# A decoder layer on eight cores: 31 dummy matmuls taken out of the middle of TensorE's program

## The chip, the cores and the metric

The kernel runs on all 8 NeuronCores of one Trainium2 chip. Each core does its own 256 rows of the input and no core waits for another. The metric is the device time in microseconds (us) of the slowest core; a time is the median of several runs. Engines are named as the profile names them: PE is TensorE's matmul pipe, PEld its weight loads, DVE is VectorE, ACT is ScalarE, POOL is GpSimd, SP issues the transfers.

## The reference, cut to what matters

One decoder layer in float32 on x of shape (32, 64, 256), flattened to 2048 rows. Three blocks, each followed by a layer normalisation of x plus the block's result:

```python
# block 1: retrieval attention, 8 heads of 128, memory of 256 entries, 3 steps
Q = layernorm(hidden, g_state, b_state) @ Wq.T
mn = layernorm(memory, g_mem, b_mem);  K, V = mn @ Wk.T, mn @ Wv.T
xi = Q
for _ in range(3):
    scores = einsum('bhsd,hnd->bhsn', xi, K) * beta
    w = entmax15(scores)              # clip(x/2 - tau, 0)^2, tau such that each row sums to 1
    xi = einsum('bhsn,hnd->bhsd', w, V)
out = xi @ Wo.T
# block 2: latent cross attention, 16 heads, context of 64 entries of width 64, rotary tables, softmax
# block 3: x @ (weight * scale[:, None]).T + bias
```

Matmuls with an array called idle, whose products nobody reads, are no part of it.

## The kernel before, in words

**Tiling.** A core has 256 rows, two tiles (0 and 1) of 128 rows. Block 1 runs as four threads called 0, 1, 2 and 3: a thread is one tile and one half of the heads (two pairs of heads, called k; threads 0 and 2 are tile 0 and tile 0's other heads, 1 and 3 those of tile 1). In each of three steps a thread does: scores (PE, two heads to one bank of 512 columns); top (DVE, the 8 largest of a row) and a bound from them; spread (ACT, scores into SBUF); three evaluations of the entmax threshold, each of which is resid (ACT or DVE, clip), moments (DVE, L768, statistics of the clipped rows) and solve (small operations, DVE in the first evaluation, POOL in the other two, which end in neg_u at L981); weights (DVE at L760 for three pairs of four, ACT for the last); turn (PE, four transposes by the identity, L1123); square (ACT, L668, out of the bank); xi (PE, L1136, eight instructions per pair); move_xi (ACT, L672). Later threads t and u do the projections, block 2 and block 3 for the two tiles. A thread p prepares weights: PE jobs numbered 0 to 25, each moved out of its bank by ACT or DVE (L515). Of these, jobs 10 to 13 are v (L1282), 14 is kv_t (L1287), 15, 16, 18 and 19 are b (L1322), 17 and 20 are r (L1296), 21 is m (L1304), 22 to 25 are a (L1313).

**What sets the order.** The table TURNS has one string per engine: the n-th letter says which thread has the n-th turn on that engine. So each engine's order is fixed, and an instruction waits on semaphores for its operands, its bank and its loads. All work behind a waiting instruction on the same engine waits too.

**The dummies.** The table WARM gives for a turn of PE a number of dummy matmuls. The function keep_warm puts them into PE's program after the wait for the bank and before the turn's own matmuls (of those that wait for operands, some only wait behind the dummies). A dummy multiplies the 128x128 array idle with itself into the bank that the turn will overwrite. Each float32 matmul is two instructions of PE in the trace, so 48 dummies are 96 rows.

```python
def keep_warm(bank, c, what):
    if plan.fast:
        for _ in range(WARM.get((c, what[0], what[1], what[3]), 0)):
            matmul(banks[:, bank, 0:P], idle[:, :], idle[:, :], start=True, stop=True)
```

A key of WARM is the thread, the stage, the step (for p the job's number) and the pair.

Of the kernel before, what the change touches and what calls it, by code (L numbers as in the profile page):

```python
# [101 lines left out]
class Plan:  # L102
# [133 lines left out]


WARM = {
    ("p", "prep", 0, 0): 14, ("p", "prep", 24, 0): 14, ("0", "turn", 1, 0): 4, ("p", "prep", 16, 0): 1,
    ("p", "prep", 12, 0): 8, ("p", "prep", 1, 0): 3, ("2", "xi", 0, 2): 1, ("1", "turn", 0, 1): 2,  # L240
    ("0", "scores", 1, 0): 1,
}


# [1206 lines left out]
```

## Time and profile before

| | |
|---|---|
| median of 3 runs | 163.92 us (163.85 to 166.25) |
| profiled execution, its own time | 164.06 us |
| its span, slowest core (core 2) | 162.4 us |
| spans, cores 0 to 7 | 161.1, 162.1, 162.4, 162.1, 160.8, 162.4, 161.7, 161.7 us |
| mean granted clock, cores 0 to 7 | 0.975, 0.988, 0.973, 0.985, 0.987, 0.972, 0.987, 0.987 |
| busy, core 2 | PE 142.3 us (88%), PEld 119.4 (73%), DVE 127.1 (78%), ACT 95.4 (59%), POOL 67.7 (42%) |

The span is from a core's first to its last instruction; the time of an execution is 1.6 us longer. Busy shares are averages over stages. The granted clock is 1.00 at 2.4 GHz and 0.50 at 1.2 GHz. In the slices of the page the engines and the clock of core 2 stand like this, each digit a tenth of a slice of 4 us:

```profile
PE   6998999939999799879899999889899989979910
DVE  0932699999999999998999999976747862975670
ACT  3132346589788868898998878588575541222000
POOL 2300505375676704677645276654443430021120
PEclk9999999996999999999999999999999999999985
```

### The profile page before, as it was taken

How to read it: one execution, taken by the hardware profiler on the slowest of the kernel's cores; microseconds unless marked ns; L12 is line 12 of the kernel's file. 1: busy time of each engine (PE TensorE's matmuls, PEld its weight loads, DVE VectorE, ACT ScalarE, POOL GpSimd, SP SyncE). 2: the span in 40 equal slices, each digit the busy share in tenths (PEclk: the TensorE clock that was granted, in tenths of full speed). 3: DMA queues.
4: the chain of work that ended last, by engine and by line, in shares of the span. 5: the costliest groups of instructions: out<-in, count | busy, mean ns of one | idle time of the engine just before them, and what ended most of it. 6: DMA issues, size and time to landing. Idle time of an engine off the chain costs nothing.

```text
span 162.4 us, 3523 instructions; the slowest of 8 cores (160.8 to 162.4 us)
## 1 busy us (share of the span) xinstructions
PE 142.3 (88%) x1071; PEld 119.4 (73%) x1071; DVE 127.1 (78%) x428; ACT 95.4 (59%) x221; POOL 67.7 (42%) x303
## 2 busy tenths in 40 slices
PE   6998999939999799879899999889899989979910
PEld 6986886726797579677699899779798958857700
DVE  0932699999999999998999999976747862975670
ACT  3132346589788868898998878588575541222000
POOL 2300505375676704677645276654443430021120
PEclk9999999996999999999999999999999999999985
DMA  3787954930699600000000700000000000000001
GB/s 116 178 163 308 254 135 91 262 103 0 240 278 299 222 4 0 0 4 2 0 0 14 242 10 0 0 4 0 0 2 4 0 0 4 0 0 6 2 31 48
DMA packets 3384, 12.29 MB, mean 76 GB/s; under 512 B 384, under 2 KB 1152, under 8 KB 2432
## 3 DMA queue, kind: packets, MB, share of 16 engines
q1 hardware_dynamic: 3360, 12.00, 26.1%
q8 instruction: 11, 0.18, 0.4%
q14 instruction: 13, 0.11, 0.2%
HBM read 11.74 MB, written 0.26 MB: 74 GB/s over the span
## 4 chain that ended last, share of the span: by engine, by line
DVE 39%; PE 29%; POOL 13%; issue 7%; DMA 6%; SPq 2%; ACT 1%; DVEq 0%; POOLq 0%
DVE moments L768 16%; DVE resid L760 6%; DMA wq<-wq_dram 6%; DVE top L736 5%; PE banks L1174 5%; PE banks L1136 3%; PE banks L1208 2%; PE banks L1276 2%; PE banks L1123 2%; PE banks L1114 2%; PE banks L1221 2%; PE banks L1322 2%; POOL sq_mean L959 2%; PE banks L1296 2%; POOL step_over L966 2%
## 5 line engine op out<-in xcount | busy, mean ns | idle before, releaser
L768 DVE BATCH_NORM_STATS2 moments<-resid 128x6 f32<-128x512 f32 x72 | 48.0, 691 | 0.1
L659 ACT ACTIVATE resid<-resid,neg_u 128x256 f32<-128x256 f32 x84 | 36.9, 503 | 13.0 <-DVE neg_u L812 6.6
L1136 PE MATMUL banks<-weights_t,v 128*128 128x128 f32 x192 | 24.6, 278 | 1.4 <-ACT weights_t L668 1.4
L1136 PEld LDWEIGHTS banks<-weights_t,v 128*128 128x128 f32 x192 | 22.9, 192 | 2.8 <-ACT weights_t L668 2.6
L652 ACT ACTIVATE resid<-banks,neg_low 128x256 f32<-128x256 f32 x48 | 19.2, 472 | 5.3 <-DVE neg_low L754 5.1
L736 DVE MAX8 top<-banks 128x8 f32<-128x256 f32 x48 | 17.8, 418 | 3.7 <-PE banks L1114 3.4
L760 DVE TENSOR_SCALAR resid<-resid,neg_u 128x256 f32<-128x256 f32 x60 | 17.6, 347 | 0.9 <-POOL neg_u L981 0.8
L1123 PE MATMUL banks<-consts,resid 128*128 128x128 f32 x96 | 14.6, 280 | 3.9 <-DVE resid L760 3.6
L1099 PE MATMUL banks<-idle 128*128 128x128 f32 x96 | 15.2, 318 | 1.7 <-POOL idle L1006 1.4
L668 ACT ACTIVATE weights_t<-banks 128x512 f32<-128x512 f32 x24 | 13.9, 596 | 4.4 <-PE banks L1123 4.2
L1099 PEld LDWEIGHTS banks<-idle 128*128 128x128 f32 x96 | 14.2, 229 | 3.1 <-issue 3.0
L1123 PEld LDWEIGHTS banks<-consts,resid 128*128 128x128 f32 x96 | 10.5, 141 | 8.0 <-DVE resid L760 6.6
L1114 PE MATMUL banks<-k_t,xi_t 128*128 128x256 f32 x64 | 16.0, 387 | 0.1
L959 POOL TENSOR_SCALAR sq_mean<-moments 128x4 f32<-128x4 f32 x24 | 6.6, 274 | 17.2 <-DVE moments L768 16.2
L1114 PEld LDWEIGHTS banks<-k_t,xi_t 128*128 128x128 f32 x64 | 11.1, 190 | 2.5 <-ACT xi_t L672 1.2
L672 ACT ACTIVATE xi_t<-banks 128x256 f32<-128x256 f32 x24 | 9.2, 382 | 3.5 <-PE banks L1136 3.5
L1276 PE MATMUL banks<-x_t,wq 128*128 128x256 f32 x32 | 7.7, 384 | 0.8 <-DMA wq<-wq_dram 0.8
L995 POOL TENSOR_TENSOR root_guess<-row_var,minus_half 128x1 f32<-128x1 f32 x6 | 3.3, 556 | 11.8 <-DVE half_var L863 11.8
L1000 POOL TENSOR_TENSOR resid<-resid,row_inv 128x512 f32<-128x512 f32 x2 | 2.1, 1042 | 14.5 <-DVE row_inv L890 14.5
L1114 PE MATMUL banks<-k_t,q_t 128*128 128x256 f32 x32 | 7.8, 384 | 0.3 <-issue 0.3
L1154 PE MATMUL banks<-wo,xi_t 128*128 128x256 f32 x32 | 7.9, 379 | 0.0
L1174 PE MATMUL banks<-row_t,latent_q 128*128 128x128 f32 x64 | 7.6, 277 | 0.0
(142 smaller groups left out, 259.0 us busy)
## 6 DMA issues: line engine op xcount, KB each, us to landing
xwo<-xwo_dram SPq DMA_DIRECT2D x2, 1024.0 KB, 6.4
xwq<-xwq_dram SPq DMA_DIRECT2D x2, 1024.0 KB, 8.8
kcq<-kcq_dram SPq DMA_DIRECT2D x2, 768.0 KB, 8.2
wo<-wo_dram SPq DMA_DIRECT2D x1, 1024.0 KB, 12.6
wqr<-wqr_dram SPq DMA_DIRECT2D x1, 768.0 KB, 5.8
wq<-wq_dram SPq DMA_DIRECT2D x2, 256.0 KB, 6.9
wq<-wq_dram SPq DMA_DIRECT2D x1, 512.0 KB, 10.0
wv<-wv_dram SPq DMA_DIRECT2D x1, 512.0 KB, 10.8
```

What stands on the lines that cost most here:

```text
L652: ins_ = nc.scalar.activation(by_head(resid0, j)[:, h, :], bank[:, h % 2, :], ACT.Relu, bias=neg_low[:, j, h:h + 1])._wait_ge(w.bound_step ...
L659: ins_ = nc.scalar.activation(by_head(resid, j)[:, h, :], by_head(resid0, j)[:, h, :], ACT.Relu, bias=neg_u[:, j, h:h + 1])._wait_ge(*found)
L668: nc.scalar.activation(weights_t[:, j, 2 * k:2 * k + 2, :], halves(slots[str(n), ("turn", s, 0, k)]), ACT.Square)._wait_ge(w.weights_turne ...
L736: ins_ = nc.vector.max(top[:, j, h, :], bank[:, h % 2, :])._wait_ge(w.scores_ready[n], pair_count(s, k))
L760: ins_ = nc.vector.tensor_scalar(by_head(resid, j)[:, h, :], by_head(resid0, j)[:, h, :], neg_u[:, j, h:h + 1], 0.0, ALU.add, ALU.max)._wa ...
L768: ins_ = nc.vector.bn_stats(moments[:, j, 2 * k:2 * k + 2, :].rearrange("p h m -> p (h m)"), r.rearrange("p h n -> p n h"))._wait_ge(there ...
L1099: matmul(banks[:, bank, 0:P], idle[:, :], idle[:, :], start=True, stop=True)
L1114: ins_ = matmul(halves(bank)[:, h % 2, :], query, k_t[:, h, :], start=True, stop=True)
L1123: ins_ = transpose(quarters(bank)[:, 2 * (h % 2) + t, :], by_head(resid, j)[:, h, P * t:P * (t + 1)], ident)
L1136: ins_ = matmul(quarters(bank)[:, h % 2, :], v[:, t, P * h:P * (h + 1)], weights_t[:, j, h, P * t:P * (t + 1)], start=(t == 0), stop=(t == ...
L1174: ins_ = matmul(chunks(j)[:, g, :], latent_q[:, t, P * g:P * (g + 1)], row_t[:, j, t, :], start=(t == 0), stop=(t == CT - 1))
L1276: ins_ = matmul(halves(number)[:, h, :], wq[:, i, t, P * h:P * (h + 1)], x_t[:, t, :], start=(t == 0), stop=(t == CT - 1))
```

## The change

The table WARM keeps its two entries for jobs 0 and 1, at the head of the program (14 and 3 dummies), and loses the other seven, which hold 31. Nothing else is changed; later lines of the file have numbers that are lower by two.

```diff
 WARM = {
-    ("p", "prep", 0, 0): 14, ("p", "prep", 24, 0): 14, ("0", "turn", 1, 0): 4, ("p", "prep", 16, 0): 1,
-    ("p", "prep", 12, 0): 8, ("p", "prep", 1, 0): 3, ("2", "xi", 0, 2): 1, ("1", "turn", 0, 1): 2,
-    ("0", "scores", 1, 0): 1,
+    ("p", "prep", 0, 0): 14, ("p", "prep", 1, 0): 3,
 }
```

PE's program around jobs 11 to 17, before (a row is the line, the operation, what it writes and reads, and how many in a row; idle is the dummies' array):

```order
L1282 MATMUL banks<-wv,mem_t 128x512
L1099 MATMUL banks<-idle 128x128 x8
L1282 MATMUL banks<-wv,mem_t 128x512 x2
L1287 MATMUL banks<-consts,kv_diag 128x128 x4
L1322 MATMUL banks<-xwo,kckv 64x256 x4
L1099 MATMUL banks<-idle 128x128
L1322 MATMUL banks<-xwo,kckv 64x256 x4
L1296 MATMUL banks<-kcq,wqr 64x128 x16
L1123 MATMUL banks<-consts,resid 128x128 x8
L1099 MATMUL banks<-idle 128x128
L1136 MATMUL banks<-weights_t,v 128x128 x8
```

And now:

```order
L1280 MATMUL banks<-wv,mem_t 128x512 x3
L1285 MATMUL banks<-consts,kv_diag 128x128 x4
L1320 MATMUL banks<-xwo,kckv 64x256 x8
L1294 MATMUL banks<-kcq,wqr 64x128 x16
L1121 MATMUL banks<-consts,resid 128x128 x8
L1134 MATMUL banks<-weights_t,v 128x128 x8
```

Jobs 12 to 14 follow job 11 at once, and two single dummies are gone from before job 16 and before thread 2's xi.

PE's program around jobs 24 and 25 (L1313), in the last step of threads 1 and 0, before:

```order
L1136 MATMUL banks<-weights_t,v 128x128 x8
L1114 MATMUL banks<-k_t,xi_t 128x256 x4
L1099 MATMUL banks<-idle 128x128 x14
L1313 MATMUL banks<-wk,xwq 128x64 x16
L1123 MATMUL banks<-consts,resid 128x128 x8
L1136 MATMUL banks<-weights_t,v 128x128 x8
```

And now:

```order
L1134 MATMUL banks<-weights_t,v 128x128 x8
L1112 MATMUL banks<-k_t,xi_t 128x256 x4
L1311 MATMUL banks<-wk,xwq 128x64 x16
L1121 MATMUL banks<-consts,resid 128x128 x8
L1134 MATMUL banks<-weights_t,v 128x128 x8
```

The sixteen matmuls of jobs 24 and 25 follow thread 1's scores at once. Between m (job 21, L1304) and thread 0's turn of step 1 four dummies are gone in the same way. The orders of DVE, ACT, POOL and SP are row for row those of before.

## Rows read from the trace of the kernel before

**Rows 1.** Cores: span and mean granted clock of each.

```profile
core 0: 161.1 us, clock 0.975
core 1: 162.1 us, clock 0.988
core 2: 162.4 us, clock 0.973
...
core 4: 160.8 us, clock 0.987
```

**Rows 2.** Page: chain by engine; dummies' count | busy, mean ns | idle.

```profile
DVE 39%; PE 29%; POOL 13%; issue 7%; DMA 6%; SPq 2%; ACT 1%; DVEq 0%; POOLq 0%
...
L1099 PE MATMUL banks<-idle 128*128 128x128 f32 x96 | 15.2, 318 | 1.7 <-POOL idle L1006 1.4
```

**Rows 3.** Timeline, PE, core 2, jobs 12 to 16: start, us, instructions [idle before].

```profile
29.52 1.95 PE L1099 MATMUL banks<-idle 128*128 128x128 f32 x16
31.31 1.88 PE L1282 MATMUL banks<-wv,mem_t 128*128 128x512 f32 x4
...
36.19 1.08 PE L1322 MATMUL banks<-xwo,kckv 128*64 128x256 f32 x8 [2.57 <-DVE v L515]
...
37.63 1.97 PE L1322 MATMUL banks<-xwo,kckv 128*64 128x256 f32 x8
```

**Rows 4.** Timeline, PE, core 1: job 16 at the clock granted there.

```profile
37.73 1.08 PE L1322 MATMUL banks<-xwo,kckv 128*64 128x256 f32 x8
```

**Rows 5.** Stretch of core 2: length, engines' busy (x count), PEclk, DMA.

```profile
37.60:41.00 3.40, 3.40 (x25) 2.59 (x26) 3.30 (x11) 3.21 (x9) 1.91 (x10) 0.50 0.02 5
```

**Rows 6.** Stretch of core 5 from its last matmul's end, columns alike.

```profile
154.90:161.70 6.80, 0.00 (x0) 0.00 (x0) 2.71 (x11) 0.00 (x0) 0.55 (x1) 0.64 0.16 46
```

**Rows 7.** The same stretch of core 6.

```profile
154.55:161.65 7.10, 0.00 (x0) 0.00 (x0) 2.71 (x11) 0.00 (x0) 0.55 (x1) 0.71 0.14 45
```

**Rows 8.** Timeline, PE, core 2, other dummies and thread 0's turn.

```profile
43.68 0.46 PE L1099 MATMUL banks<-idle 128*128 128x128 f32 x2 [0.33 <-ACT weights_t L668]
...
63.27 0.71 PE L1099 MATMUL banks<-idle 128*128 128x128 f32 x4
...
70.71 1.16 PE L1099 MATMUL banks<-idle 128*128 128x128 f32 x8
72.83 1.18 PE L1123 MATMUL banks<-consts,resid 128*128 128x128 f32 x8 [0.96 <-DVE resid L760]
```

**Rows 9.** Timeline, DVE, core 2: top of two threads.

```profile
47.27 1.63 DVE L736 MAX8 top<-banks 128x8 f32<-128x256 f32 x4
...
79.06 1.41 DVE L736 MAX8 top<-banks 128x8 f32<-128x256 f32 x4
```

**Rows 10.** Timeline, ACT, core 2: thread 1's square in step 0.

```profile
65.23 0.61 ACT L668 ACTIVATE weights_t<-banks 128x512 f32<-128x512 f32 x1
```

**Rows 11.** Timeline, PE, core 2, around jobs 24 and 25.

```profile
96.47 3.29 PE L1099 MATMUL banks<-idle 128*128 128x128 f32 x28
99.60 3.68 PE L1313 MATMUL banks<-wk,xwq 128*128 128x64 f32 x32
103.65 0.66 PE L1123 MATMUL banks<-consts,resid 128*128 128x128 f32 x4 [0.37 <-DVE resid L760]
...
105.21 2.07 PE L1136 MATMUL banks<-weights_t,v 128*128 128x128 f32 x16
```

**Rows 12.** Timeline, ACT, core 2, behind thread 0's xi.

```profile
107.31 0.38 ACT L672 ACTIVATE xi_t<-banks 128x256 f32<-128x256 f32 x1 [0.55 <-PE banks L1136]
...
108.41 1.71 ACT L659 ACTIVATE resid<-resid,neg_u 128x256 f32<-128x256 f32 x4 [0.22 <-POOL neg_u L981]
```

**Rows 13.** Timeline, DVE, core 2, thread 1's last moments and what follows POOL.

```profile
109.59 1.30 DVE L768 BATCH_NORM_STATS2 moments<-resid 128x6 f32<-128x512 f32 x2
...
113.00 0.18 DVE L774 RECIPROCAL step_inv<-step_den 128x4 f32<-128x4 f32 x1 [1.38 <-POOL step_den L975]
```

**Rows 14.** Timeline, POOL, core 2, thread 1's last solve.

```profile
110.98 0.23 POOL L959 TENSOR_SCALAR sq_mean<-moments 128x4 f32<-128x4 f32 x1 [2.16 <-DVE moments L768]
```

## The prediction, made before the result was known

> **What bounds the kernel now.** I read the listing of the cores first, then the chain of waits, then the timelines of PE, DVE, ACT and POOL where dummies stand. The chain is DVE for 39% of the span and PE for 29%, POOL 13% [rows 2]: an attention thread goes DVE, POOL, DVE, PE, ACT in turn, and four threads share the engines. No one engine is the bound, so a change on PE costs or gains only where PE's product is waited for. All dummies together are 96 rows of 15.2 us [rows 2]; the 31 that go are 62 rows, and of the chain two singles are a part (43.68, 0.46 us, is one).
>
> The second thing to see is the clock. Cores 0 and 2 have a mean granted clock of 0.975 and 0.973, cores 1 and 4 of 0.988 and 0.987 [rows 1]; core 5, at 0.972, belongs to the first kind, cores 3, 6 and 7 to the second. On core 2 the difference is one stretch, 37.6 to 41.0 us, at 0.50, the 1.2 GHz level [rows 5]. It stands behind PE's longest gap in the middle, 2.57 us until 36.19 [rows 3], which all eight cores have: three fell behind it, five did not. At the end of the program PE is idle for good: the mean of 0.64 over 6.80 us on core 5 means that the clock held for 6.80 x (2 x 0.64 - 1) = 1.9 us after the last matmul, and on core 6 7.10 x (2 x 0.71 - 1) = 3.0 us [rows 6, 7]; those are the shortest and the longest of the eight. So idle time of 1.9 us can bring the clock down, and none outlasted 3.0 us.
>
> **The change, part by part.** PE loses 31 dummies in seven places; the orders of the other engines stay, and nothing is added. The question at each place is whether PE's next work could start earlier, and how long PE is then idle.
>
> *Eight before job 12.* They occupy PE from 29.52 to 31.31, 1.79 us; then come jobs 12 to 14, then the gap until 36.19, ended by DVE's copy of job 11's v [rows 3]. DVE's order is fixed, so the copy does not move. Jobs 12 to 14 come 1.79 us earlier, which ACT, busy then, does not use, and the gap grows to 2.57 + 1.79 = 4.36 us. That is longer than any end that held its clock, so I expect the low level on all eight cores, from the moment PE resumes or before. What does a low stretch cost here? Cores 0 and 2 against 1 and 4: mean spans of 161.75 and 161.45, so 0.3 us [rows 1]. In it the eight rows of a job b take 1.97 us where core 1 needs 1.08 [rows 3, 4]. After the change jobs 15 and 16 would both be low: twice 0.9 us instead of once, less the single dummy between them. Against 0.3 us that core 2 pays already, I take **+0.1 us** (0 to +0.9, a second b at the low level with nothing hidden).
>
> *One before thread 2's xi.* Dummy and xi wait for the same square; the dummy takes 0.46 us of PE behind it, and the time passes through ACT and thread 2's scores to DVE's top [rows 8]. DVE does four tops in 1.63 us there and in 1.41 where nothing is late [rows 9]. I take **-0.2 us** (0 to -0.46).
>
> *Two before thread 1's turn, single ones before job 16 and thread 0's scores.* The two take 0.71 us [rows 8], but the square that reads the turn starts at 65.23 with no idle time before it [rows 10]: ACT is the late one. The scores wait for a move by ACT that is later than the dummy. **0** (0 to -0.7).
>
> *Four before thread 0's turn of step 1.* The turn starts at 72.83 because of DVE's resid; PE has been idle for 0.96 us [rows 8]. Without dummies it is idle from 70.71 to 72.83, 2.1 us: between the 1.9 us of core 5's end and the gap of 2.57 us after which three of eight fell. Half a chance of a low stretch. A stretch of 3.4 us at 1.97 for 1.08 loses 3.4 x (1 - 1.08 / 1.97) = 1.5 us of PE's work; of thread 0's next tops, which stand at 79.06 [rows 9], I estimate at most 0.3 us late, since PE is waited for there only by the third. **+0.1 us** (0 to +1.5).
>
> *Fourteen before job 24.* They run from 96.47 to 99.60, and jobs 24 and 25 take 3.68 us behind them; then PE waits until 103.65 for DVE's resid [rows 11]. Nobody needs the two jobs before the queries much later, so their earlier start gains nothing. They end at 96.47 + 3.68 = 100.15, and PE is idle for 3.5 us where it was idle for 0.37. That is longer than the 3.0 us which the clock held at most: a low stretch on every core, beginning between about 102 us (1.9 after 100.15, as on core 5 at the end) and 105 (1.4 after PE resumes, as on core 2 at 37.6 [rows 3, 5]). Under it lie thread 0's turn and its xi at 105.21, 16 rows in 2.07 us [rows 11]. Here PE is waited for: ACT's move at 107.31 had been idle 0.55 us for xi, and behind it in ACT's order comes the resid at 108.41, idle only 0.22 us for POOL [rows 12]. That resid feeds the second of thread 1's moments, which DVE begins half-way from 109.59, at 110.24 [rows 13], while ACT is done at 110.12: another 0.1 us of slack. Behind the moments POOL has been idle for 2.16 us [rows 14], and DVE then waits 1.38 us for POOL [rows 13], so what reaches the moments reaches the chain. A low stretch that covers the whole xi delays it by 1.5 us; 1.5 - 0.22 - 0.12 = 1.2 us arrive. One that lies early, on the turns with their waits, delays by nothing. The slowest of eight cores counts, and they stand at different points of it, so I take **+0.9 us** (0 to +1.5).
>
> Sum: 0.1 - 0.2 + 0 + 0.1 + 0.9 = +0.9 us. On the profiled execution, 164.06 us with a span of 162.4, that is 164.96; it ran 0.14 us above the median of 163.92. On the median: **164.8 us**.
>
> One rule speaks against this change: the Trainium skill, "TensorE: Matmul & The Clock Gate", in "Why this matters for your kernels", advises to leave no long idle gap between bursts of matmuls, lest the clock go back to half rate. The rows agree in kind: gaps alone separate cores 0 and 2 from 1 and 4 [rows 1, 5]. Read as a rule about throughput it would charge each fall in full, and the sum would be that of the third rival; the rows charge 0.3 us for the one fall that this kernel shows.
>
> **The rivals.**
>
> *Covered.* The low stretches come and cost nothing, as the one of core 2 nearly does, because xi has more slack than I found or the stretch falls on the waits. For it: 0.3 us between cores 0, 2 and 1, 4 is no more than their other differences. Against it: ACT idle for xi [rows 12]. The time: 163.92 - 0.2 + 0.1 + 0.1 = 163.9 us.
>
> *Faster: PE was in the way.* The dummies in front of ready work (0.46 us at 43.68, 0.71 at 63.27 [rows 8]) come off the chain in full, and low stretches cost nothing: 163.92 - 0.7 = 163.2 us, with both counted to the extent that they do not hide behind each other. It decides if ACT's order has slack at 65.23, and there it shows none. All seven places at their full length would be far more, but the two long ones end in waits for DVE.
>
> *Slower in full.* Every low stretch loses its PE work to the chain: 1.5 us behind jobs 24 and 25, 1.5 at thread 0's turn and 0.6 more at jobs 15 to 17 than now, 3.6 us: 167.5. It decides if xi, scores and tops stand in the chain at both places; at 72.83 the waits are DVE's and speak against it, and the 0.3 us speaks against it at 36.19.
>
> That the change would not do what it says is excluded: in PE's order only the rows of idle are missing.
>
> **How the numbers follow.** My forecast, a delay of 0.4 to 1.6 us: 0.50. Covered: 0.25. Faster: 0.12. Slower in full or nearly so: 0.13. The time is that of the likeliest, 164.8. The range takes in the covered case and most of the faster one, and reaches up through the bounds of the largest term to the lower part of the third rival: 163.3 to 166.5. It leaves out about half of the faster case (0.06) and two thirds of the slow one (0.09). Two per cent, about what a measurement of this kernel can tell from no change, are 3.3 us: below 160.6 there is nothing but an error in my reading (0.02), above 167.2 lies part of the slow case (0.06), and 0.92 are left within.
>
> **What would show it.** In the profile after: a PE gap of about 4.4 us before job 15 and of about 3.5 us before thread 0's last turn; the mean granted clock near 0.96 on all eight cores, with low stretches after both gaps; ACT's move of thread 0's last xi later by up to 1.5 us, and the resid, thread 1's moments and POOL's solve behind it later by some 0.9 us, with the final operations shifted alike; thread 2's xi at 43.7 instead of 44.0 us. Wrong would be: no low stretch behind the 3.5 us gap; a xi as late as said with the moments where they were; or a first low stretch that moves thread 2's first turn by a microsecond.

## The result, and the profile after

The changed kernel takes 166.48 us (median), the kernel before 164.2 us beside it on the same chip: a ratio of 1.0134, with a 95% interval of 1.0115 to 1.0152, that is 2.2 us slower. The ratio leaves out executions in which one die ran slower at a lower clock. The forecast was 0.9 us slower, so 1.3 us of it were not foreseen (the time forecast, 164.8, also went out from 163.92 for the kernel before, which beside the change took 0.3 us more). The profiled execution took 166.07 us, 2.0 more than that of before.

Spans and clocks, in the listing of the cores:

```profile
core 0: 162.4 us, clock 0.956
...
core 4: 164.4 us, clock 0.926
```

All eight clocks lie between 0.926 and 0.958 now; before they were 0.972 to 0.988 [rows 1]. Where, the clock row of the page's slices of core 4 shows; under it stand the chain's shares by engine and the group of the moments (its last numbers: busy and mean ns, then idle before and what ended it):

```profile
PEclk9999999965999999975999999569999999999995
...
PE 46%; DVE 31%; POOL 10%; issue 6%; ACT 4%; DVEq 0%; POOLq 0%
...
L766 DVE BATCH_NORM_STATS2 moments<-resid 128x6 f32<-128x512 f32 x72 | 48.3, 692 | 2.4 <-ACT resid L657 2.2
```

The clock dips three times, at about 35, 74 and 105 us. The chain runs over PE for 46% of the span where it was 29%, and over DVE for 31% where it was 39% [rows 2]. DVE has waited 2.2 us for ACT's resid ahead of moments; this group's whole idle time was 0.1 us before:

```profile
L768 DVE BATCH_NORM_STATS2 moments<-resid 128x6 f32<-128x512 f32 x72 | 48.0, 691 | 0.1
```

The three dips stand behind three gaps of PE. On core 4, timeline of PE (start, us, instructions, idle before):

```profile
35.58 3.68 PE L1320 MATMUL banks<-xwo,kckv 128*64 128x256 f32 x16 [4.26 <-DVE v L513]
...
72.51 1.97 PE L1121 MATMUL banks<-consts,resid 128*128 128x128 f32 x8 [2.07 <-DVE resid L758]
74.41 3.76 PE L1134 MATMUL banks<-weights_t,v 128*128 128x128 f32 x16
...
104.89 2.18 PE L1121 MATMUL banks<-consts,resid 128*128 128x128 f32 x8 [3.50 <-DVE resid L758]
```

and the clock in the stretches around them (length, busy time of PE, PEld, DVE, ACT and POOL, PEclk, DMA):

```profile
34.27:41.09 6.82, 5.51 (x36) 4.28 (x38) 6.59 (x26) 6.08 (x16) 3.97 (x20) 0.50 0.12 29
71.81:78.64 6.83, 6.13 (x26) 5.75 (x27) 5.71 (x21) 4.82 (x13) 4.51 (x23) 0.50 0.00 1
102.53:109.36 6.83, 4.47 (x20) 4.04 (x21) 6.06 (x25) 3.83 (x9) 4.66 (x23) 0.50 0.00 0
```

The gaps are 4.26, 2.07 and 3.50 us, where they were 2.57, 0.96 and 0.37 [rows 3, 8, 11]. Thread 0's turn of step 1 takes 1.97 us instead of 1.18 [rows 8]. I call the places A (before job 15), E (thread 0's turn of step 1) and F (thread 0's last turn). All eight cores have a stretch at 0.50, the 1.2 GHz level, at all three; each lasts 3.4 or 6.8 us.

What that costs can be read on DVE, whose order is the same in all kernels here. I laid the 428 instructions of DVE of a core beside those of before (median of its eight cores), both counted from the copy of v that ends gap A. In before all eight cores then agree within 0.2 us to the end, cores 0, 2 and 5 with their low stretch at A too. In the changed kernel DVE falls behind at the three places and nowhere else by more than 0.15 us:

| place | gap before, after (us) | cores low before, after | DVE later behind it: stretch of 3.4 us | of 6.8 us |
|---|---|---|---|---|
| A | 2.57, 4.26 | 3, 8 | -0.07 to 0.05 | 0.03, 0.29 |
| E | 0.96, 2.07 | 0, 8 | 0.48 to 0.84 | 1.40, 1.54 |
| F | 0.37, 3.50 | 0, 8 | 0.58 to 0.79 | 1.02 to 1.14 |

Core 4 has the dear case each time: 0.29 + 1.54 + 1.12 = 2.95 us, and its last DVE instruction is 2.96 us late. It was among the earliest cores before (160.8 us [rows 1]), which is why the slowest span has grown by 2.0 only, though that of core 4 has grown by 3.6. (I read before and after on one chip; the experiments ran on three others, each kernel beside the kernel before on its own chip, and ratios are given against that.)

How the delay arrives at F is seen on core 4. Timeline of ACT there:

```profile
110.07 0.38 ACT L670 ACTIVATE xi_t<-banks 128x256 f32<-128x256 f32 x1 [0.81 <-PE banks L1134]
...
110.83 1.70 ACT L657 ACTIVATE resid<-resid,neg_u 128x256 f32<-128x256 f32 x4
```

The timeline of DVE, where thread 1's moments stand:

```profile
110.83 0.71 DVE L766 BATCH_NORM_STATS2 moments<-resid 128x6 f32<-128x512 f32 x1
112.56 0.71 DVE L766 BATCH_NORM_STATS2 moments<-resid 128x6 f32<-128x512 f32 x1 [1.02 <-ACT resid L657]
...
115.38 0.18 DVE L772 RECIPROCAL step_inv<-step_den 128x4 f32<-128x4 f32 x1 [1.38 <-POOL step_den L973]
```

And POOL's first operation behind them:

```profile
113.35 0.23 POOL L957 TENSOR_SCALAR sq_mean<-moments 128x4 f32<-128x4 f32 x1 [3.29 <-DVE moments L766]
```

ACT's move waits 0.81 us for xi where it waited 0.55, its resid follows without a pause where it had 0.22 of idle time [rows 12], and the second moments, which had followed the first at once, wait 1.02 us. POOL's idle time grows from 2.16 to 3.29 us [rows 14], and DVE's wait for POOL behind it stays 1.38 [rows 13]. This is the path that the prediction names.

At E the chain of waits of core 4 (start, us, what) runs through four pieces of PE and then through ACT:

```profile
72.51 1.97 PE banks L1121 x8
74.48 3.68 PE banks L1134 x16
78.16 2.02 PE banks L1112 x8
80.19 0.45 PE banks L1121 x4
...
80.66 1.09 ACT weights_t L666 x2
81.75 0.80 ACT resid L657 x2
```

In DVE's timeline of the same core it is idle twice there:

```profile
77.70 0.70 DVE L766 BATCH_NORM_STATS2 moments<-resid 128x6 f32<-128x512 f32 x1 [0.58 <-ACT resid L657]
...
79.44 1.55 DVE L734 MAX8 top<-banks 128x8 f32<-128x256 f32 x4
...
82.57 0.70 DVE L766 BATCH_NORM_STATS2 moments<-resid 128x6 f32<-128x512 f32 x1 [0.61 <-ACT resid L657]
```

Before, on the same core, both of these moments followed at once:

```profile
76.54 0.69 DVE L768 BATCH_NORM_STATS2 moments<-resid 128x6 f32<-128x512 f32 x1
...
80.59 0.69 DVE L768 BATCH_NORM_STATS2 moments<-resid 128x6 f32<-128x512 f32 x1
```

Thread 0's tops, the ones that the prediction looked at, are hardly slowed: 1.55 us instead of 1.41 [rows 9]. The 0.58 us before them is a resid of thread 3 that stands on ACT behind the late moves of xi, and the 0.61 behind them a resid that stands behind squares of the next turn, late on PE. Together 0.58 + 0.14 + 0.61 = 1.33 of the 1.54 us; the rest is in small pieces.

### The profile page after: what moved, and what is told of

It reads as the page before. It is cut to its first block, busy times and chain, and to the rows that moved or that the text cites. A ratio compares the mean times of both kernels' runs of the same rounds, so it can differ in the third digit from the quotient of the medians.

```text
span 164.4 us, 3399 instructions; the slowest of 8 cores (162.4 to 164.4 us)
## 1 busy us (share of the span) xinstructions
PE 139.4 (85%) x1009; PEld 117.8 (72%) x1009; DVE 128.0 (78%) x428; ACT 95.6 (58%) x221; POOL 67.5 (41%) x303
## 4 chain that ended last, share of the span: by engine, by line
PE 46%; DVE 31%; POOL 10%; issue 6%; ACT 4%; DVEq 0%; POOLq 0%
DVE moments L766 13%; PE banks L1134 7%; PE banks L1112 5%; PE banks L1172 4%; PE banks L1121 4%; PE banks L1274 4%; PE banks L1097 4%; DVE top L734 4%; DVE resid L758 4%; PE banks L1206 2%; PE banks L1320 2%; PE banks L1219 2%; PE banks L1265 2%; PE banks L1294 2%; ACT resid L657 1%
## 5 line engine op out<-in xcount | busy, mean ns | idle before, releaser
L1134 PE MATMUL banks<-weights_t,v 128*128 128x128 f32 x192 | 27.3, 299 | 1.9 <-ACT weights_t L666 1.8
L1134 PEld LDWEIGHTS banks<-weights_t,v 128*128 128x128 f32 x192 | 25.6, 212 | 3.6 <-ACT weights_t L666 3.4
L1121 PE MATMUL banks<-consts,resid 128*128 128x128 f32 x96 | 15.9, 304 | 7.2 <-DVE resid L758 7.1
L1121 PEld LDWEIGHTS banks<-consts,resid 128*128 128x128 f32 x96 | 12.0, 154 | 10.6 <-DVE resid L758 9.4
L1320 PE MATMUL banks<-xwo,kckv 128*64 128x256 f32 x32 | 5.8, 515 | 4.3 <-DVE v L513 4.3
L1097 PE MATMUL banks<-idle 128*128 128x128 f32 x34 | 6.8, 387 | 1.4 <-POOL idle L1004 1.4
L1112 PEld LDWEIGHTS banks<-k_t,q_t 128*128 128x128 f32 x32 | 5.8, 190 | 2.5 <-issue 1.9
```

The costliest lines, as they stand in the source:

```text
L1112: ins_ = matmul(halves(bank)[:, h % 2, :], query, k_t[:, h, :], start=True, stop=True)
L1121: ins_ = transpose(quarters(bank)[:, 2 * (h % 2) + t, :], by_head(resid, j)[:, h, P * t:P * (t + 1)], ident)
L1134: ins_ = matmul(quarters(bank)[:, h % 2, :], v[:, t, P * h:P * (h + 1)], weights_t[:, j, h, P * t:P * (t + 1)], start=(t == 0), stop=(t == ...
```

## The experiments

### Which of the places it is

Four kernels put dummies back into the changed one. Diffs are against the changed kernel's table. First E's four alone:

```diff
-    ("p", "prep", 0, 0): 14, ("p", "prep", 1, 0): 3,
+    ("p", "prep", 0, 0): 14, ("p", "prep", 1, 0): 3, ("0", "turn", 1, 0): 4,
```

> The change with one entry put back: four dummies before thread 0's turn of step 1; the gap of 3.5 us before thread 0's last turn stays. Theory 'clock': each long gap of PE is followed by a low stretch, which delays a move by ACT and then DVE. Then no low stretch near 72 us, DVE no later than before the change at 81 us, and the whole delay comes at 104 to 111 us: 0.6 to 1.1 us by core. Time 164.9 to 165.4 against 164.2 before and 166.5 with all 31 gone. Rival 'first gap': most of the 2.2 us comes from the 4.4 us gap at 31 to 36 us; then this run stays at 166 or above. Rival 'early jobs': the four dummies matter only by what they hold back, nothing stands behind them here but the turn that waits anyway, so putting them back changes nothing: 166.5.

Measured: 167.83 us, ratio 1.011 (1.0087 to 1.0133). No core is low at E, and DVE is late there by nothing (at most 0.04 us). At F all eight are low for 6.8 us, and DVE is 1.02 to 1.64 us later. So what E costs hangs on its four dummies, and F alone can cost more than my bound of 1.5 us. A costs more here than on the first chip: core 4, whose span is the longest, has a stretch of 6.8 us there and is 1.07 us late behind it, before F adds 1.02.

F's fourteen alone:

```diff
-    ("p", "prep", 0, 0): 14, ("p", "prep", 1, 0): 3,
+    ("p", "prep", 0, 0): 14, ("p", "prep", 1, 0): 3, ("p", "prep", 24, 0): 14,
```

> The change with the other entry put back: fourteen dummies before job 24; the 2.1 us gap before thread 0's turn of step 1 stays. Theory 'clock': low stretches near 72 to 78 us on all or most cores, DVE later by 0.5 us where such a stretch lasts 3.4 us and by 1.5 us where two follow each other, nothing added at 104 to 111 us. Time 164.9 to 165.9. Rival 'first gap': 166 or above, with the delay already there at 60 us.

Measured: 166.27 us, ratio 1.0004 (0.9981 to 1.0028). F is undisturbed on all cores. E is low on all eight, DVE 0.45 to 0.85 us later behind 3.4 us and 1.52 and 1.66 behind 6.8. By that the kernel should be slower by a microsecond; the time says no, and that is taken up under "A gain at the end".

Both:

```diff
-    ("p", "prep", 0, 0): 14, ("p", "prep", 1, 0): 3,
+    ("p", "prep", 0, 0): 14, ("p", "prep", 1, 0): 3, ("0", "turn", 1, 0): 4, ("p", "prep", 24, 0): 14,
```

> Both entries put back, the eight before job 12 and the five single or double dummies stay out. Theory 'clock': the first gap alone costs 0 to 0.3 us on DVE, since PE has slack up to 42 us; time 164.0 to 164.5, the same as before the change. Rival 'first gap': 165.5 or above. Rival 'PE was in the way', by which the single dummies delayed ready work: 163.6 or below.

Measured: 165.07 us, ratio 0.995 (0.9926 to 0.9974). No low stretch and no delay at E and F. The loss is theirs: against this kernel, on the same chip, opening E again costs 1.2 us (166.27) and opening F 2.8 (167.83). The two add up to more than the change lost on the first chip; the stretches at F are all the long ones here, and the end of the program, taken up below, has a part in it. That the kernel even beats the one before is taken up at the end.

E's four, and F's fourteen put behind jobs 24 and 25 instead of ahead of them:

```diff
-    ("p", "prep", 0, 0): 14, ("p", "prep", 1, 0): 3,
+    ("p", "prep", 0, 0): 14, ("p", "prep", 1, 0): 3, ("0", "turn", 1, 0): 4, ("0", "turn", 2, 0): 14,
```

> As the run before, but the fourteen dummies stand behind jobs 24 and 25 instead of ahead of them, directly before thread 0's last turn: the two jobs start early as in the change, the gap behind them is filled. Theory 'clock': no low stretch at 102 to 109 us, and the time of the run with both entries put back, within 0.4 us. Rival 'early jobs', by which the two jobs and their copies disturb other work when they come 3.1 us earlier: DVE late by 0.6 us or more at 111 us with the clock at 1.00, 165.0 or above.

Measured: 165.07 us, ratio 0.9939 (0.9917 to 0.9961). On core 3, the timeline of PE:

```profile
96.51 3.68 PE L1311 MATMUL banks<-wk,xwq 128*128 128x64 f32 x32
100.03 3.34 PE L1097 MATMUL banks<-idle 128*128 128x128 f32 x28
103.70 0.66 PE L1121 MATMUL banks<-consts,resid 128*128 128x128 f32 x4 [0.32 <-DVE resid L758]
```

The granted clock is 1.00 from 100 to 112 us. The jobs now come as early as in the changed kernel, and nothing is lost: what hurt at F was the idle time in front of the turn, not the early jobs. Dummies behind the jobs do as well as dummies ahead of them.

### Controls, and the rest of the change

The kernel before once more, with nothing but a comment added, and the changed kernel once more, both on a second chip of the experiments:

> The kernel before, run as an experiment, so that there is a profile of it from the same chip as the runs beside it. On the first experiments' chip all cores were granted 0.81 of full clock from about 15 or 20 to 34 or 38 us, which the first profile of before does not show. Every theory: ratio 1.000 within 0.003. Theory 'eight dummies lengthen the 0.81 stretch' (to explain why the run with both entries put back was 0.5 per cent faster than before there): the 0.81 stretch ends later here than in the run beside it without the eight, at 38 us or after. Theory 'single dummies': it ends at the same point.

Measured: 165.85 us, ratio 0.9997 (0.9976 to 1.0019). The control is level. The stretch at 0.81 ends at 31.6 to 35.1 us here and at 31.6 to 37.1 without the eight dummies (below): they do not make it end later.

> The change as it is, on the same chip as the other three. Additive costs by place (theory 'clock', from the runs before: 0.9 us for the 2.1 us gap, 2.7 us for the 3.5 us gap, less 0.8 us for what the rest gives back there): 1.013 to 1.018. If the two gaps are not additive, because a core that is late at the first has its second low stretch elsewhere, 1.011 or less.

Measured: 167.78 us, ratio 1.0094 (1.0068 to 1.012). Seven cores are low at E (DVE 0.45 to 0.73 us late, 1.47 behind 6.8 us), all eight at F (0.63 to 0.75, and 1.08 to 1.46). At A two cores are 1.05 us late. The prices of the first chip of the experiments had made me expect 1.013 or more if they add; on DVE they do add (core 7: 0.16, 1.47 and 1.08 us, 2.70 at its last instruction), but five of the eight stretches at F are the short ones here. Core 4 is the one that did not fall at E. Its timeline of PE there:

```profile
73.79 1.18 PE L1121 MATMUL banks<-consts,resid 128*128 128x128 f32 x8 [2.08 <-DVE resid L758]
```

its clock over this turn and what follows:

```profile
73.79:79.50 5.71, 5.39 (x32) 4.05 (x32) 5.12 (x19) 5.05 (x12) 4.17 (x21) 1.00 0.01 1
```

The same turn on core 6 of the kernel with F's fourteen back, which did fall:

```profile
75.18 1.97 PE L1121 MATMUL banks<-consts,resid 128*128 128x128 f32 x8 [2.15 <-DVE resid L758]
```

and the clock over it:

```profile
75.18:80.60 5.42, 5.42 (x24) 5.12 (x25) 4.29 (x16) 3.67 (x9) 3.82 (x20) 0.50 0.00 2
```

The same instructions behind nearly the same gap (2.08 and 2.15 us), once at 1.00 and once at 0.50. DVE of core 4 is 0.02 us late behind it, that of core 6 1.52 us. It is the clock that costs, not the missing dummies and not the gap.

Only the eight of A out, all others kept:

```diff
-    ("p", "prep", 0, 0): 14, ("p", "prep", 1, 0): 3,
+    ("p", "prep", 0, 0): 14, ("p", "prep", 1, 0): 3, ("0", "turn", 1, 0): 4, ("p", "prep", 24, 0): 14, ("p", "prep", 16, 0): 1, ("2", "xi", 0, 2): 1, ("1", "turn", 0, 1): 2, ("0", "scores", 1, 0): 1,
```

> The kernel before without the eight dummies before job 12, all others kept. Theory 'clock' with slack at 31 to 42 us: DVE late by 0 to 0.3 us at 53 us on cores whose low stretch lasts 3.4 us, 0.3 to 1.1 us where it goes on behind 42 us. In time 0.998 to 1.004 if the chip grants full clock before; 0.994 to 0.997 if it grants 0.81 there and the eight dummies lengthened that.

Measured: 166.37 us, ratio 1.0016 (0.9996 to 1.0035). Seven of eight cores are low at A. A stretch of 3.4 us costs DVE 0 to 0.15 us there, the one of 6.8 us 1.21.

Only the single and double ones out:

```diff
-    ("p", "prep", 0, 0): 14, ("p", "prep", 1, 0): 3,
+    ("p", "prep", 0, 0): 14, ("p", "prep", 1, 0): 3, ("0", "turn", 1, 0): 4, ("p", "prep", 24, 0): 14, ("p", "prep", 12, 0): 8,
```

> The kernel before without the single and double dummies (before job 16, thread 2's first xi, thread 1's first turn, thread 0's second scores), the three long rows kept. By the prediction's term for thread 2's xi: 0.2 us faster, 0.999. By the two profiles already at hand, in which DVE came only 0.06 us earlier: 1.000. If these dummies stood in the way where the clock is 0.81: 0.996 or less.

Measured: 165.93 us, ratio 0.9991 (0.9971 to 1.0012). The time can't tell the 0.2 us that the prediction took off for the dummy before thread 2's xi from nothing, as both lie within the interval; DVE can, and it gained some 0.04 us against the control on the mean of the cores behind this place.

### How much idle time

Half of the dummies at E, and half behind the jobs at F:

```diff
-    ("p", "prep", 0, 0): 14, ("p", "prep", 1, 0): 3,
+    ("p", "prep", 0, 0): 14, ("p", "prep", 1, 0): 3, ("0", "turn", 1, 0): 2, ("0", "turn", 2, 0): 7,
```

> The change with both gaps half filled: two dummies before thread 0's turn of step 1 (gap about 1.5 us instead of 2.1 without and 1.0 with four), seven before its last turn, behind jobs 24 and 25 (gap about 2 us instead of 3.5). Theory 'clock, by length of the gap': in the runs so far gaps of 1.0 us brought no low stretch on any core, gaps of 2.1 us on 23 of 24 cores, gaps of 3.5 us on all. So no or few low stretches at the first place, DVE unmoved there, and low stretches on most cores at the second, of 3.4 us and for 0.6 to 0.8 us of DVE. Time 0.997 to 1.003 of before. If any gap counts in proportion to its length, both places show half of their price on every core instead.

Measured: 167.19 us, ratio 1.0086 (1.0054 to 1.0119). Core 3, the timeline of PE:

```profile
74.58 1.18 PE L1121 MATMUL banks<-consts,resid 128*128 128x128 f32 x8 [1.51 <-DVE resid L758]
...
106.14 0.66 PE L1121 MATMUL banks<-consts,resid 128*128 128x128 f32 x4 [1.91 <-DVE resid L758]
```

and the clock behind the two gaps:

```profile
76.56:79.98 3.42, 3.42 (x17) 3.24 (x16) 3.19 (x14) 2.65 (x7) 2.28 (x12) 0.50 0.01 2
107.28:110.70 3.42, 3.42 (x17) 3.42 (x18) 2.71 (x8) 1.62 (x4) 2.21 (x13) 0.50 0.00 0
```

Two cores of eight fall behind 1.4 to 1.5 us at E (DVE 0.69 and 0.71 late), four of eight behind 1.9 us at F (0.78 to 1.12). The others lose nothing at either place. Over all runs, cores low at these two places by the idle time in front:

| gap (us) | 0.3 to 1.1 | 1.4 to 1.5 | 1.9 | 2.1 | 3.5 |
|---|---|---|---|---|---|
| cores low, of those traced | none | 2 of 8 | 4 of 8 | 31 of 32 | 32 of 32 |

A half-filled gap is thus no half of the loss: with eight cores, of which the slowest counts, a quarter or half of them is nearly as dear as all (1.0086 here, 1.0094 for the whole change on the second chip).

The length of a gap is not all that counts. At A three of eight cores fell behind 2.57 us in before, fewer than behind 2.1 us at E; one of 16 fell behind 1.2 to 1.9 us there in the control and in the kernel without the single dummies, and 80 of 88 behind 3.2 to 4.4 us in the kernels without the eight. At the ends of all these programs the clock fell 1.9 to 5.2 us after PE's last matmul. What makes the places differ is not shown.

### Which path the delay takes

Two theories on the path were tried by moving one turn in ACT's string. At F: ACT's copy of job 25's product stands between thread 0's late move of xi and thread 1's resid; it is put behind the resid and the squares after it (with E's four dummies back):

```diff
-            "210311232100p00p2122232311t133tt3133t3t3tuutuuuuutfu",
+            "210311232100p0021p22232311t133tt3133t3t3tuutuuuuutfu",
...
+    ("0", "turn", 1, 0): 4,
```

> The first run (four dummies at thread 0's turn back, the 3.5 us gap open) with one step of ACT moved: the copy of job 25, which stands between thread 0's last move and the resids that thread 1's moments wait for, goes behind those resids. Theory 'the low stretch reaches DVE by way of ACT's order': low stretches at 102 to 111 us as before, DVE's delay there smaller by the copy's 0.5 to 0.6 us, so 0.1 to 0.3 us for a stretch of 3.4 us and 0.5 to 1.1 us for one of 6.8 us; time 1.006 to 1.009 instead of 1.011. Rival 'PE's own lateness arrives': the turns and xi behind carry the delay and nothing changes, 1.011.

Measured: 166.83 us, ratio 1.0079 (1.0051 to 1.0107). Core 0 has its low stretch 2.19 us before to 4.64 us behind the DVE resid that releases the turn, and core 4 of the kernel with only E's four back has it 2.21 us before to 4.61 behind: the same stretch, with the copy moved and not. DVE is 1.00 and 1.02 us late. DVE's timeline on core 4 of the kernel with the copy where it was:

```profile
112.81 0.71 DVE L766 BATCH_NORM_STATS2 moments<-resid 128x6 f32<-128x512 f32 x1
114.41 0.71 DVE L766 BATCH_NORM_STATS2 moments<-resid 128x6 f32<-128x512 f32 x1 [0.89 <-ACT resid L657]
```

and on core 0 of the one with the copy moved:

```profile
110.13 0.71 DVE L766 BATCH_NORM_STATS2 moments<-resid 128x6 f32<-128x512 f32 x1
111.28 0.70 DVE L766 BATCH_NORM_STATS2 moments<-resid 128x6 f32<-128x512 f32 x1 [0.43 <-ACT resid L657]
...
114.73 0.70 DVE L766 BATCH_NORM_STATS2 moments<-resid 128x6 f32<-128x512 f32 x1 [0.46 <-ACT resid L657]
```

The wait falls from 0.89 to 0.43 us, by about what the copy takes, and the next moments, which had not waited, now wait 0.46. ACT's order is the path, as read, but what I expected of the edit was wrong: behind xi ACT is full for 3.6 us, and moving a piece of it moves the bill to the next wait. That the ratio lies in the range I gave for this edit (1.006 to 1.009) is thus no sign for it.

At E: thread 3's resid, for which DVE waited 0.58 us, is put ahead of thread 0's first move of xi on ACT (with F's fourteen back):

```diff
-    "ACT": "ppppp00pp022p2233pp1221p0332p22212033001p0232330033p0313221p101p332211003030p2221202033122p3303p1121"
+    "ACT": "ppppp00pp022p2233pp1221p0332p22212033001p0232330033p0313221p101p332211003300p2221202033122p3303p1121"
...
+    ("p", "prep", 24, 0): 14,
```

> The second run (fourteen dummies before job 24 back, the 2.1 us gap open) with two steps of ACT exchanged: thread 3's second resid goes ahead of thread 0's first move of xi. Theory 'by way of ACT's order': DVE's wait for that resid (0.58 us on the slowest core of the change) goes, and of the 0.45 to 0.85 us for a stretch of 3.4 us 0 to 0.4 us are left; time 0.996 to 0.999 instead of 1.000. Rival: the move, which now comes 0.9 us later, delays the scores and DVE's tops, and the place costs as much as it did or more: 1.000 to 1.004.

Measured: 165.94 us, ratio 1.0035 (1.0005 to 1.0066). DVE is 0.41 to 0.76 us late behind 3.4 us and 1.46 and 1.51 behind 6.8, as without the move. Core 4's low stretch (0.11 us before to 6.72 behind the DVE resid) is that of core 6 above, which was 1.52 late. DVE of core 4:

```profile
80.77 1.63 DVE L734 MAX8 top<-banks 128x8 f32<-128x256 f32 x4 [0.49 <-PE banks L1112]
...
83.98 0.70 DVE L766 BATCH_NORM_STATS2 moments<-resid 128x6 f32<-128x512 f32 x1 [0.61 <-ACT resid L657]
```

The wait for the resid is gone (these moments start at 78.47 with no idle time), and the tops behind it wait 0.49 us for PE's scores and take 1.63 us instead of 1.53. So at E the path that binds is PE's own row of turn, xi, scores and next turn, as the chain of core 4 has it; ACT's resid stood in parallel with it and was as late. My theory that this one resid was the way fell.

The price follows from the stretch alone. At F, counted from the start of the DVE resid that releases the turn, over three kernels (changed, E's four back, copy later):

| low from .. to (us) | 0.30 .. 3.71 | 0.85 .. 4.26 | -2.21 .. 4.61 | -2.19 .. 4.64 | -1.54 .. 5.29 | -1.47 .. 5.36 | -0.28 .. 6.55 |
|---|---|---|---|---|---|---|---|
| DVE later (us) | 0.58 | 0.79 | 1.02 | 1.00 | 1.31 | 1.34 | 1.62 |

What lies before the turn is free, and what lies in the first 1.3 us behind its release is too: in the half-filled kernel a stretch from 1.27 to 4.68 costs 1.00 us, as much as the long ones that end there. So the price goes by where the stretch ends. From 3.71 to 5.36 us each further us costs a little under 0.5 us (0.76 for 1.65), and behind about 6 us, when xi is done, nothing more (1.58 us at 5.85 on core 2 with the copy later, 1.62 at 6.55).

### A gain at the end

The version with E's four and fourteen behind the jobs was run again on a third chip:

> The run with both long gaps filled, the fourteen behind jobs 24 and 25, once more, to see whether its 0.994 of before stands. What speaks for it: the eight and the singles cost DVE 0.2 us at 36 to 42 us where the clock is 0.81 before. What speaks against it: without the eight alone 1.0016, without the singles alone 0.9991, and low stretches of 6.8 us at the first gap cost up to 1.2 us. I expect 0.996 to 1.000.

Measured: 164.79 us, ratio 0.9944 (0.9922 to 0.9966), as on the first: a version that beats the kernel before by some 0.6%, 0.7 and 1.0 us on the two chips, and so the changed one too. But the eight alone (1.0016) and the single ones alone (0.9991) gain nothing, and DVE has little of it: counted from the copy of v, its last instruction stands 0.14 us earlier than in the control of before, on the mean of the cores (the profile of the control is from another chip). The rest lies behind DVE's last instruction. The last write of 128 KB, issued 0.5 us behind the start of that instruction, lands after 2.39 us on the mean of its cores (2.20 in its first run, 2.57 with both back, 2.50 with F's fourteen back), but after 3.28 us in the control of before and 3.38 without the eight. The view of DMA over the write's stretch, core 3 of the control of before (queues with packets, MB and their share of 16 engines' time; issues with KB and us to landing):

```profile
q1 hardware_dynamic: 284, 0.26, 31.2%
q8 instruction: 1, 0.02, 2.7%
...
out_dram<-out_row SPq DMA_DIRECT2D x1, 128.0 KB, 3.1
```

and core 3 of the version's first run:

```profile
q1 hardware_dynamic: 288, 0.26, 35.4%
...
out_dram<-out_row SPq DMA_DIRECT2D x1, 128.0 KB, 2.0
```

In the control a 16 KB load of instructions by queue q8 falls into the write; in the version the same queue has loaded 16 KB twice some 2 us before DVE's last instruction and loads again some 3 us behind it. Over the 14 profiles with 8 cores each, 112 ends: in 74 such a load starts within 1.9 us of the last write's issue, and the write takes 2.64 to 3.99 us, median 3.30; in 38 it does not, and it takes 2.05 to 3.16, median 2.17. By kernel, all eight ends of before, of the changed kernel, of either part of the change alone and of the one with the copy moved have it, seven with E's four back, six of the half-filled one, two and three in the two with F's fourteen back (the three with thread 3's resid moved), none in the three profiles of the kernels with 35 dummies. This also bears on the open point above: with F's fourteen back, of the microsecond lost at E some 0.8 us (3.28 - 2.50) are given back at the end. That the number of PE's matmuls sets when the load comes (1045 in the faster kernels, 1071 before, 1009 after) would fit and was not tried by itself; that the load is what makes the write slow is not shown either, only that they go together. The result it does not explain: before and after both have the load, and their last writes take 3.57 and 3.36 us on the mean.

## Why the prediction was right or wrong

**The mechanism** held: gaps where PE waits for DVE anyway, longer without dummies, then the 1.2 GHz level under work that PE's product is waited for. The direction held. The size did not: 2.2 us instead of 0.9, and the step that failed is E. That 166.48 us still lies within 163.3 to 166.5, at its very edge, is luck. What I had reached up for was F's bound and a part of the third rival, not a loss at E; and core 4, which lost 2.96 us, happened to be the core with the earliest copy of v and the quickest last write. (Nor are two per cent the least that can be told apart here: the interval is 0.2% to either side.)

**E, "half a chance of a low stretch ... at most 0.3 late".** Both halves missed. 2.1 us of idle time brought the clock down on 31 of 32 cores, not on half (the half leaned on A, and A behaves otherwise, as said), and DVE was 0.48 to 1.54 us late. I looked for whoever needs PE's scores, found the tops with slack, and stopped. I did not follow PE's row on to the next turn, whose squares hold up a resid on ACT, nor the moves of xi, which hold up thread 3's resid in ACT's fixed order. The third rival, which charged E with 1.5 us in full, was nearer there; "at 72.83 the waits are DVE's and speak against it" was a wrong argument, since a wait ahead of a row says nothing on who waits behind it.

**F, +0.9 (0 to +1.5).** Gap (3.50 us), low stretches on all cores and the path came as said; they cost 0.58 to 1.14 us in the changed kernel, near the term. The upper bound was too low: 1.64 us where turn and xi lie wholly under it. That all cores fall was right (32 of 32 with this gap), but not by the limit of 3.0 us behind it: at the ends of the experiments' programs the clock held for up to 5.2 us.

**The length of a stretch** I took as 3.4 us throughout, from the one that the trace of before showed [rows 5]. Behind these gaps 6.8 us is common too: on two of eight cores at A and E and four at F. It makes E twice as dear, and in each profile with the full gap at least one core has it.

**A, +0.1 from a fall that costs 0.3 us.** The term's size is about right on this chip (0.29 at most), its source was not. The copy of v comes at 34.8 us on the mean of cores 0 and 2 and on that of 1 and 4; the 0.3 us between them is in the last write, which takes 3.6 us from issue to landing on the mean of the one pair and 3.3 on that of the other. Counted from the copy, a fall in before costs at most 0.08 us. On the experiments' chips a stretch of 6.8 us at A cost from nothing to 1.07 us, and 1.21 in the kernel without the eight, more than the bound of 0.9: the place has slack, but not for every stretch. Comparing spans of cores mixes what comes before the event into its price. The price of 0.3 us was also what made the rule look weak (next).

**The dummy before thread 2's xi (C), -0.2, and the other single ones, 0.** The xi came 0.3 to 0.46 us earlier on six cores, counted from the copy of v, about as said, but DVE gained at most 0.07 us of it; the ratio without all five, 0.9991, can't tell 0.2 us from nothing.

**The rule.** The Trainium skill, "TensorE: Matmul & The Clock Gate", in "Why this matters for your kernels", advises against long idle gaps between bursts of matmuls. The trace agrees, behind gaps of 2.1 us already: at E and F each fall of the clock cost 0.41 to 1.66 us over all runs, and with the gaps filled the kernel lost nothing there. Charging every fall in full, 3.6 us in all, would have been about as far off as I was (2.2): it holds where PE's rows are waited for, as at E, and at A only for some of the long stretches.

**The sum.** On core 4, per term: A 0.29 for 0.1, C 0 for -0.2, E 1.54 for 0.1, F 1.12 for 0.9. Of the 2.05 us between 2.95 and 0.9, E has 1.44.

## What to carry to other kernels

An idle gap of PE costs nothing in itself (0.02 us on the core that kept its clock behind 2.08 us), and what stands behind it may pay: follow PE's rows behind the gap to all who read them, through the fixed orders of the other engines, before calling a fall of the clock cheap. Dummies are needed only where the gap is, in front of the turn that ends it, and need not stand in the way of jobs that could run earlier. At E and F they had to leave no more than about 1 us: behind 1.1 us or less no core fell, behind 1.4 some did. Price an event on a core by aligning two traces on an instruction ahead of it, not by comparing spans, and look at the tail behind the last computation separately, as 1 us can come or go there with nothing of the change behind it.

## What the hardware showed that I had not expected

The low stretches behind gaps are 3.4 or 6.8 us long, and the same gap of 2.1 us gives on different cores the one, the other, or none.

On the three chips of the experiments all cores of every kernel, before too, have a granted clock of 0.81, between its two levels, for 10 to 24 us, starting 14 to 21 us into the program (on four cores a shorter one follows), which the chip of the first two profiles does not show. Core 3 of the control:

```profile
18.00:31.00 13.00, 13.00 (x48) 9.95 (x47) 11.20 (x41) 6.15 (x15) 2.91 (x10) 0.81 0.41 127
```

Before takes 165.5 to 166.1 us on these chips and 164.2 on the first. There the eight dummies of A are in the way: with them DVE is 0.17 to 0.47 us late at some 40 us on cores 4 to 7, without them it is not. The Trainium skill, "TensorE: Matmul & The Clock Gate", Part 1, describes such a state (1.95 GHz) once three cores of a die run dense matmuls; the trace agrees in its height and onset on three chips of four. By the Trainium skill it lasts as long as the load does; here it ended at 26 to 38 us, and PE's matmuls went on at 1.00 (core 3 of the control from 33 to 36 us).

And a last write with a load of instructions beginning in it lands about 1.1 us later (median 3.30 against 2.17), and an edit far from it can bring such a load or take it away.
